# Row gathers of the edge attention counted per tile instead of per pair of tiles, with all engine orders filled anew

## The diff under test

- The number of list places is kept for each tile (`tile_slots`) and not for a pair, and so is the number of indirect DMAs that is issued.
- A table `LIKELY` has a rank for each of the 32 tiles of a half. `LEAST`, two below it and at least 1, is the number of places that are fetched without a test of the tile's number; four more are tested one by one, then a group up to `LEAST` + 8, then the rest. Before, two places went without a test for every pair, and up to ten were tested one by one.
- A batch's gathers are two pieces of the GpSimd order: one per tile, where there had been one for the first three places of both tiles and one for the rest. The scheduler's estimate for a piece follows `LIKELY`.
- `count_due`, which computes on VectorE how many DMAs a batch has to wait for, follows the new cuts.
- `PREFER_A`, `PREFER_C` and `SHARED_AFTER` (when the passes of the shared expert come) have new values throughout, so the order of the tasks on each engine changes in both phases. The tasks themselves stay.

```diff
-SLOT_CUTS = (0, 2, 3, 4, 5, 6, 7, 8, 9, 10, 12, 14, 18, CAP)
-PIECE_AT = (0, 2, 13)
-PIECES_OF_PAIR = len(PIECE_AT) - 1
+LIKELY = 3 * (2,) + 4 * (3,) + 7 * (4,) + 5 * (5,) + 4 * (6,) + 4 * (7,) + (8, 9, 9, 10, 12)
+LEAST = tuple(max(n - 2, 1) for n in LIKELY)
+SINGLES, FEW = 4, 8
+PIECES_OF_PAIR = AT_TILES
...
-def pair_rows(pool, env, room, pair, piece, landed):
-    n = pool.value_load(env.pair_slots[0:1, pair:pair + 1], min_val=0, max_val=CAP)
+def tile_rows(pool, env, room, t, landed):
+    n = pool.value_load(env.tile_slots[0:1, t:t + 1], min_val=0, max_val=CAP)
     def fetch(a, z):
-        for t in (2 * pair, 2 * pair + 1):
-            for j in range(a, z):
-                gather_rows(pool, env, room[:, t % AT_TILES, j, :], env.own_rows[:, t, ROW + j:ROW + j + 1].bitcast(U32), landed)
+        for j in range(a, z):
+            gather_rows(pool, env, room[:, t % AT_TILES, j, :], env.own_rows[:, t, ROW + j:ROW + j + 1].bitcast(U32), landed)
     def fetch_from(cuts):
         if cuts:
             a, z = cuts[0]
             with pool.If(n > a):
                 fetch(a, z)
                 fetch_from(cuts[1:])
-    cuts = list(zip(SLOT_CUTS, SLOT_CUTS[1:]))[PIECE_AT[piece]:PIECE_AT[piece + 1]]
-    if piece == 0:
-        fetch(*cuts.pop(0))
-    fetch_from(cuts)
+    least = LEAST[t % HALF]
+    cuts = [least + k for k in range(SINGLES + 1)] + [least + FEW, CAP]
+    fetch(0, least)
+    fetch_from(list(zip(cuts, cuts[1:])))
...
-    "clear": [(DVE, 8.0)], "begin": [(DVE, 3.5), (ACTE, 0.7), (DVE, 3.5)], "rows": [(POOL, 8.5)], "edge": [(DVE, 3.2)], "fall": [(ACTE, 0.45)], "total": [(DVE, 4.6)], "xin": [(SP, 0.6)],
+    "clear": [(DVE, 8.0)], "begin": [(DVE, 3.5), (ACTE, 0.7), (DVE, 3.5)], "edge": [(DVE, 3.2)], "fall": [(ACTE, 0.45)], "total": [(DVE, 4.6)], "xin": [(SP, 0.6)],
...
+def rows_long(k):
+    return [(POOL, 1.3 * LIKELY[k] + 0.3)]
...
-                    pair_rows(pool, env, R.rows[b % len(R.rows)], b, piece, rows_in[b % len(R.rows)])
+                    tile_rows(pool, env, R.rows[b % len(R.rows)], k, rows_in[b % len(R.rows)])
...
-        pairs = most.rearrange("p (i u) -> p i u", u=2)
-        link(v.tensor_tensor(env.pair_f[:, now], pairs[:, :, 0], pairs[:, :, 1], ALU.max))
-        link(v.tensor_scalar(env.pair_f[:, now], env.pair_f[:, now], float(CAP), None, ALU.min))
-        link(v.tensor_copy(env.pair_slots[:, now], env.pair_f[:, now]))
+        link(v.tensor_scalar(env.tile_f[:, tiles], most, float(CAP), None, ALU.min))
+        link(v.tensor_copy(env.tile_slots[:, tiles], env.tile_f[:, tiles]))
...
-    "r": (5369.0, 1464.0), "res": (-4337.0, -290.0), "rh": (3113.0, 585.0), "rows": (-723.0, 308.0), "save": (-370.0, -426.0), "se": (-742.0, 557.0),
+    "r": (8429.0, 2418.0), "res": (-2938.0, 2726.0), "rh": (2410.0, 1417.0), "rows": (-3169.0, -653.0), "save": (-243.0, 561.0),
...
-SHARED_AFTER = (0, 3, 6, 17, 19, 31, 40, 88)
+SHARED_AFTER = (0, 3, 6, 15, 17, 31, 40, 96)
...
-                    pair_rows(pool, env, R.rows[b % 2], HALF // AT_TILES + b, piece, edge_rows_in[b % 2])
+                    tile_rows(pool, env, R.rows[b % 2], HALF + k, edge_rows_in[b % 2])
```

More of the change, by code:

```diff
@@ L140, in edge_logits @@
     link(v.tensor_scalar(pen, wanted, float(NODES * ROW_STEP), -BIG, ALU.is_ge, ALU.mult))
-    due = dve.value_load(env.rows_due[half][0:1, u, b // len(R.rows):b // len(R.rows) + 1], min_val=16 * AT_TILES * SLOT_CUTS[1], max_val=16 * CAP * HALF // 2)
+    due = dve.value_load(env.rows_due[half][0:1, u, b // len(R.rows):b // len(R.rows) + 1], min_val=16 * AT_TILES * min(LEAST), max_val=16 * CAP * HALF // 2)
     dve.wait_ge(rows_landed[u], due)
@@ L182, in __init__ @@
         self.last_acc = self.take([NT, 16])
-        self.due_f, self.due_step = self.take([1, NT // 2])[:, 0, :], self.take([1, NT // 2])[:, 0, :]
+        self.least, self.over, self.due_f, self.due_step = (self.take([1, NT])[:, 0, :] for n in range(4))
         self.due_sum = [self.take([u, AT_BATCHES // u]) for u in EDGE_ROOMS]
@@ L192, in count_due @@
     v = nc.vector
[L193 to L199, removed]
+    for t in range(0, NT):
+        if t % HALF == 0 or LEAST[t % HALF] != LEAST[t % HALF - 1]:
+            run = len([n for n in LEAST if n == LEAST[t % HALF]])
+            ins = v.memset(L.least[:, t:t + run], float(LEAST[t % HALF]))
+    link(ins)
+    link(v.tensor_tensor(L.over, env.tile_f[:, :], L.least, ALU.subtract))
+    link(v.tensor_scalar(L.due_f, L.over, 0.0, float(SINGLES), ALU.max, ALU.min))
+    link(v.tensor_scalar(L.due_step, L.over, float(SINGLES), float(FEW - SINGLES), ALU.is_gt, ALU.mult))
+    link(v.tensor_tensor(L.due_f, L.due_f, L.due_step, ALU.add))
+    link(v.tensor_tensor(L.due_f, L.due_f, L.least, ALU.add))
+    link(v.tensor_scalar(L.due_step, L.least, -1.0, float(CAP - FEW), ALU.mult, ALU.add))
+    link(v.scalar_tensor_tensor(L.due_step, L.over, float(FEW), L.due_step, ALU.is_gt, ALU.mult))
+    link(v.tensor_tensor(L.due_f, L.due_f, L.due_step, ALU.add))
+    by_tile = L.due_f.rearrange("p (i u) -> p i u", u=AT_TILES)
+    link(v.tensor_tensor(L.due_step[:, 0:NT // AT_TILES], by_tile[:, :, 0], by_tile[:, :, 1], ALU.add))
+    link(v.tensor_scalar(L.due_step[:, 0:NT // AT_TILES], L.due_step[:, 0:NT // AT_TILES], 16.0, None, ALU.mult))
     for h, rooms in enumerate(EDGE_ROOMS):
@@ L534 @@
 PREFER_A = {
[L535 to L542, removed]
@@ L543 @@
-    "nn": (-1202.0, 581.0), "norm0": (2154.0, -1329.0), "norm1": (2279.0, -653.0), "norm2": (2663.0, -310.0), "norm3": (1179.0, 1583.0),
-    "o": (832.0, 1282.0), "ot": (1670.0, -1154.0), "out": (712.0, 1294.0), "own": (-525.0, -2403.0), "prepare": (-665.0, 1136.0),
[5 rows of a table removed]
+    "adjT": (1409.0, 1591.0), "att": (3059.0, 4002.0), "begin": (-2544.0, -2748.0), "c1": (652.0, 314.0), "c2": (-1945.0, -950.0),
+    "clear": (-4069.0, 109.0), "comb": (219.0, -796.0), "count": (99.0, 1350.0), "cv": (2642.0, 821.0), "dist": (1227.0, 186.0),
@@ new lines @@
+    "edge": (4407.0, -1703.0), "encode": (-1062.0, 1327.0), "ends": (-2784.0, -1030.0), "fall": (-1204.0, 804.0), "fetch": (2430.0, 3473.0),
+    "fill": (3662.0, 1393.0), "first": (-1107.0, -3263.0), "fold": (-1171.0, -1064.0), "gate1": (58.0, 821.0), "gate2": (-304.0, 3157.0),
+    "gate3": (3943.0, 2561.0), "gates": (29.0, 224.0), "gb": (-1098.0, 635.0), "ghn": (3210.0, -168.0), "gin": (1444.0, 3755.0),
+    "gt": (-491.0, -174.0), "hh": (1470.0, 855.0), "index": (1531.0, -1992.0), "keep": (793.0, 1248.0), "keys": (4694.0, 279.0),
@@ new lines @@
+    "l0agg": (1305.0, -2525.0), "l0out": (1153.0, -911.0), "last": (-3317.0, -638.0), "lg": (-4701.0, 534.0), "lists": (2674.0, -111.0),
+    "load": (-950.0, 853.0), "loada": (-817.0, -1074.0), "most": (856.0, 1307.0), "msg": (25.0, 437.0), "nmp": (-1359.0, -1764.0),
+    "nn": (-328.0, -579.0), "norm0": (2666.0, -1124.0), "norm1": (1596.0, -637.0), "norm2": (2878.0, -1274.0), "norm3": (2150.0, 2207.0),
+    "o": (817.0, 1450.0), "ot": (2760.0, -2510.0), "out": (2724.0, 1021.0), "own": (-3498.0, -3010.0), "prepare": (-164.0, 1819.0),
@@ L643, in work_a @@
                    "v1": CHUNKS1 * GROUPS, "v2": EXPERTS1 * GROUPS, "res": EXPERTS1 * GROUPS, "own": owns, "last": 1, "clear": 1, "begin": HALVES, "rows": AT_BATCHES * PIECES_OF_PAIR, "edge": AT_BATCHES, "fall": AT_BATCHES, "total": AT_BATCHES, "gates": 1, "xin": XINS})
-    long = lambda n, k: sort_long(units[k]) if n == "sort" else [(DVE, INDEX[k][1])] if n == "index" else LONG_A[n]
+    long = lambda n, k: sort_long(units[k]) if n == "sort" else [(DVE, INDEX[k][1])] if n == "index" else rows_long(k) if n == "rows" else LONG_A[n]
     in_turn = {"y": N0, "weigh": N0, "comb": N0}
@@ L1841, in index_steps @@
     for h in range(HALVES):
-        tiles, now = slice(h * HALF, (h + 1) * HALF), slice(h * HALF // 2, (h + 1) * HALF // 2)
+        tiles = slice(h * HALF, (h + 1) * HALF)
         dve.wait_ge(maxdeg_done, h + 1)
@@ L1877 @@
 LONG = {
-    "rows": [(POOL, 7.5)], "edge": [(DVE, 3.9), (ACTE, 0.4), (DVE, 4.1)], "late": [(POOL, 0.3), (DVE, 19.0), (ACTE, 0.3), (DVE, 13.0)],
+    "edge": [(DVE, 3.9), (ACTE, 0.4), (DVE, 4.1)], "late": [(POOL, 0.3), (DVE, 19.0), (ACTE, 0.3), (DVE, 13.0)],
     "load2": [(SP, 2.0)], "sum": [(DVE, 2.25)], "lift": [(DVE, 2.7), (POOL, 3.2)], "lift_end": [(DVE, 0.3), (ACTE, 3.9)], "climb": [(ACTE, 3.9)], "enter_end": [(DVE, 2.5)],
@@ L1893 @@
 PREFER_C = {
[L1894 to L1901, removed]
@@ L1902 @@
-    "settle": (409.0, -825.0), "settle_end": (899.0, 868.0), "soften": (2618.0, 1044.0), "store": (-1967.0, 56.0), "sum": (-4725.0, -651.0),
-    "take": (1010.0, 2409.0), "xt": (-4171.0, 2182.0)}
-SHARED_AFTER = (0, 3, 6, 17, 19, 31, 40, 88)
+    "adj": (-120.0, 917.0), "agg": (682.0, -388.0), "back": (991.0, 1292.0), "blend": (3125.0, 2862.0), "blend_end": (4416.0, -1613.0),
+    "climb": (593.0, -918.0), "compare": (3056.0, 658.0), "conv": (-822.0, -527.0), "ease": (891.0, 143.0), "ease_end": (-1505.0, 5667.0),
@@ new lines @@
```

(13 more changed lines are left out.)

## The computation

```python
def _L1_ffn_ref(x, W_gat, att_src, att_dst, b_gat, ln_gamma, ln_beta, W1, b1, W2, b2, edge_index):
    h = (x_flat @ W_gat).reshape(M, HEADS, NUM_EXPERTS)
    src = jnp.concatenate([edge_index[0], loops])
    dst = jnp.concatenate([edge_index[1], loops])
    e = jax.nn.leaky_relu(a_src[src] + a_dst[dst], negative_slope=0.2)
    e_max = jax.ops.segment_max(e, dst, num_segments=M)
    ee = jnp.exp(e - e_max[dst])
    denom = jax.ops.segment_sum(ee, dst, num_segments=M)
    msg = h[src] * (ee / (denom[dst] + 1e-16))[:, :, None]
    agg = jax.ops.segment_sum(msg, dst, num_segments=M).reshape(M, HEADS * NUM_EXPERTS) + b_gat
    scores = _layernorm(agg, ln_gamma, ln_beta).reshape(M, HEADS, NUM_EXPERTS).mean(1)
    topk_s, topk_i = jax.lax.top_k(scores.reshape(Bc, Nc, NUM_EXPERTS), TOP_K)
    w = jax.nn.softmax(topk_s, axis=-1)
    for ei in range(NUM_EXPERTS):
        g = jnp.where(topk_i == ei, w, 0.0).sum(-1)
        hh = jax.nn.gelu(x @ W1[ei] + b1[ei], approximate=False)
        out = out + g[..., None] * (hh @ W2[ei] + b2[ei])
```

## The kernel as it stood

| | before |
|---|---|
| median of 3 runs | 2797.84 us (2797.29 to 2801.29) |
| the profiled execution | 2798.21 us, its span 2796.4 us |
| granted TensorE clock, mean | 0.897 |
| busy: TensorE / VectorE / ScalarE / GpSimd | 2234.9 (80%) / 1778.3 (64%) / 1368.1 (49%) / 1307.3 (47%) us |

### One profiled run, no edit

One profiled execution on the slowest core, in us unless ns is written; L12 is line 12 of the kernel. 1 busy time (PEld: TensorE's weight loads), 2 busy tenths in 40 slices (PEclk: granted clock), 3 DMA queues, 4 the chain that ended last, 5 costly groups with the idle time before them and its releaser, 6 DMA issues. The chain is left out here.

```text
span 2796.4 us, 40730 instructions
## 1 busy us (share of the span) xinstructions
PE 2234.9 (80%) x12080; PEld 1656.4 (59%) x12080; DVE 1778.3 (64%) x4734; ACT 1368.1 (49%) x3026; POOL 1307.3 (47%) x1219
## 2 busy tenths in 40 slices
PE   4989898999999897888605156588999989999990
PEld 2544545464555554655405155588988979889880
DVE  5999989777788575333476852766465585744512
ACT  3554647474756553555404053465546545444440
POOL 1011100100010575567755777416737767667776
PEclk9999999998999998999857577799999999999995
DMA  4010104000010214222231212345536554566662
GB/s 154 1 40 1 32 12 96 16 17 20 13 32 1 54 29 124 79 76 77 60 122 50 76 39 72 84 124 146 136 92 161 157 153 129 145 146 168 168 160 74
DMA packets 235651, 233.09 MB, mean 83 GB/s; under 512 B 60877, under 2 KB 185535, under 8 KB 234514
## 3 DMA queue, kind: packets, MB, share of 16 engines
q1 hardware_dynamic: 200626, 184.23, 22.6%
q0 software_dynamic: 34784, 46.03, 8.7%
HBM read 168.22 MB, written 68.45 MB: 85 GB/s over the span
## 5 line engine op out<-in xcount | busy, mean ns | idle before, releaser
L998 POOL TENSOR_TENSOR a_rstd<-a_var,minus_half 128x4 f32<-128x4 f32 x64 | 99.0, 1547 | 828.7 <-DVE a_var L1552 821.6
L2184 POOL DMA_INDIRECT c_slots<-sent,c_tokens_of_slots x340 | 355.4, 1045 | 236.0 <-issue 97.2
L1657 DVE TENSOR_TENSOR room<-room 128x768 f32<-128x768 f32 (+2 forms) x312 | 369.6, 1208 | 31.1 <-ACT room L1394 23.3
L2449 ACT ACTIVATE weights_f<-bank,c_expert 128x256 f32<-128x256 f32 x680 | 277.2, 471 | 207.5 <-PE bank L2230 207.1
L2230 PE MATMUL bank<-c_experts_w,weights_f 128*128 x2720 | 342.7, 281 | 24.1 <-ACT weights_f L2449 22.3
L2230 PEld LDWEIGHTS bank<-c_experts_w,weights_f 128*128 128x128 f32 x2720 | 331.5, 197 | 36.8 <-issue 33.5
L2230 PE MATMUL bank<-c_slots_t,c_expert 128*128 128x256 f32 x1360 | 338.6, 394 | 12.0 <-ACT weights_f L2449 5.4
L2230 PEld LDWEIGHTS bank<-c_slots_t,c_expert 128*128 128x128 f32 x1360 | 254.2, 197 | 48.3 <-issue 15.9
L1028 PE MATMUL bank<-a_h1p,weights_a 128*128 128x512 f32 x544 | 247.2, 605 | 2.3 <-ACT a_dist_exp L1371 2.3
L2646 DVE TENSOR_TENSOR c_made<-bank,c_expert 128x256 f32<-128x256 f32 x170 | 72.1, 424 | 239.0 <-PE bank L2230 221.4
L82 POOL DMA_INDIRECT got_room<-table_dram,own_rows x184 | 192.8, 1048 | 67.0 <-issue 66.7
(11 more groups left out here) (532 smaller groups left out, 4542.0 us busy)
## 6 DMA issues: line engine op xcount, KB each, us to landing
c_expert<-packed_dram SPq DMA_DIRECT2D x170, 322.0 KB, 3.4
made<-c_made SPq DMA_DIRECT2D x170, 128.0 KB
results_dram<-a_results SPq DMA_DIRECT2D x64, 256.0 KB, 2.2
room<-results_dram SPq DMA_DIRECT2D x16, 1024.0 KB, 6.8
room<-in_adj SPq DMA_DIRECT2D x32, 256.0 KB, 5.5
sent<-c_rows_to_send SPq DMA_DIRECT2D x32, 256.0 KB, 3.1
c_slots<-sent,c_tokens_of_slots POOLq DMA_INDIRECT x340
a_adj<-in_adj SPq DMA_DIRECT2D x16, 256.0 KB, 3.1
```

The costliest lines, as they stand in the source:

```text
L998: rstd.did(g_.tensor_tensor(st.rstd[:, :], st.var[:, :], env.minus_half[:, 0:GT], ALU.pow), what, k)
L1657: v.tensor_tensor((dv[:, :, 0, :], other(dv))[j], sv[:, :, 0, :], other(sv), (ALU.min, ALU.max)[j]).then_inc(sort_step, 1)
L2184: pool.indirect_dma_start(out=XS[p.r % S_BUFS][:, j, :], out_offset=None, in_=env.sent_dram[p.q], in_offset=bass.IndirectOffsetOnAxis(ap=T ...
L2449: go(H[p.m % 2][:, c, :], U[c // 2][:, (c % 2) * SLOT:(c % 2 + 1) * SLOT], func, bias=bias).then_inc(hidden, 1)
```

## On the chip

The kernel now needs 1.6% less time.

The changed kernel takes 2753.22 us (median of 4 executions, 2749.05 to 2757.93) against 2799.57 us: a ratio of 0.9838, 95% interval 0.9823 to 0.9853. That is 46 us less, where 21 were forecast.

What follows compares the result with a forecast made beforehand. The prediction took GpSimd to bound the kernel around the change, with TensorE full later. Gathers and count operations gave -12 us, the new orders -9 us: 2798 - 21 = 2777 us, range 2744 to 2806 us.

Steps and rivals of the forecast that it cites:

- Fewer gathers: GpSimd's row gathers: 7 fewer in the first half, about 8 in the second; -12 us, counting operations included.
- Tests cost next to nothing: GpSimd's gather stretch from 1255.28 to 1367.90 us: tests are hidden while gathers are queued; no separate time given.
- The orders: All engines: estimates following the ranks let gathers start earlier and fill TensorE's 51.02 us hole; -9 us, least certain term.
- The premise that GpSimd bounds the kernel: Around the change: GpSimd issues 178 then 184 gathers, one in about 1.30 us, and sets the time.

## Looking back

### Why the time fell by 46 us where 21 were forecast

The attention runs in batches of two tiles: GpSimd issues the row gathers, VectorE makes the scores, ScalarE takes their exponential, and VectorE's sums then free the buffer of rows that a later batch's gathers wait for. ScalarE and TensorE work on another layer in between.

**The main cause** is a wrong number in the scheduler that writes each engine's order. It took every piece of row gathers for 8.5 us, 17 us a batch, and so put the batches' exponentials about 12 tasks apart in ScalarE's order. Early batches have 4 to 8 gathers of 1.3 us. They were fetched in time and then waited for ScalarE's turn, VectorE with them, and GpSimd for the buffers: seven pauses, 31.5 us. With the per-tile counts in place and nothing else new, the kernel takes 2784.4 us, and the pauses stay; with the estimate of the first phase's gathers made true as well, it takes 2763.3 us, and they are gone. The same correction in the old kernel, with its counts, gives 17.5 us. Making the estimate 11 us a piece instead costs 47.6 us with the same gathers.

**The parts**, as differences of medians: counts -12.4 us, estimate in the first phase -21.1, the new preferences there -7.0, the second phase's orders -3.0, which leads from 2796.8 to 2753.2 us. (The kernel before took 2796.8 us beside the first of these runs and 2799.6 us beside the changed kernel; these 2.8 us are the rest of the 46.) They were taken off in that order; the preferences without the new estimate brought 0.9 us, and the second phase's orders with the first phase's old ones made it 3.2 us slower, so the last term is not told from zero.

**Fewer gathers: right in sum.** Seven and nine fewer were issued, where seven and eight had been counted. The forecast's 12 us for them (with 1 us for the count's own operations) measured 12.4 us with the old orders. The halves came out otherwise than forecast: 5.1 us in the first, where 6 to 9 were forecast, and 10.5 us from the second on, where 6 were, by two profiles 15.6 us apart. With the new orders, where the first half's gathers follow without a pause, 17 more of them cost 19.8 us.

**Tests cost next to nothing: right.** The forecast said that tests and value loads are hidden while gathers are queued. With all but one place of a tile tested, the kernel was 5.8 us slower, of which three additional gathers account for some 3.9 (an estimate, 3 x 1.3 us), and the first half's gathers took no longer than before.

**The orders: the step that failed.** The forecast gave them 9 us, because better estimates would let the gathers start earlier and fill TensorE's idle 51 us between the phases. They are worth 31.2 us (2784.4 to 2753.2), and by another way. The first gather starts at 1103.0 against 1105.0 us, and TensorE's idle time mostly moves: 14 us ahead of the second phase's first matmul, but 65 us soon after, where there were 37. What went is the wait inside the first half. The premise that GpSimd bounds the kernel there was wrong up to 1255 us: VectorE and ScalarE held it up. The old profile showed it: the gathers of the first half had 91.2 us of idle time labelled issue, and 178 of the usual 0.30 us are 53. The forecast looked at the stretch from 1255 us on, where the gathers run without a pause, and took it for the whole stage. Of the 38 us more, most are the seven pauses between 1153 and 1255 us, the last of which, 2.35 us, stands in the very row it quoted; nearly all of the rest is a wait ahead of the first gather, which the change leaves (6.0 us after it, 7.9 before).

**What carries the pace.** With only the 16 exponentials moved in ScalarE's order, all pauses of the first half vanish and its last gather starts at 1331.1 us, as with the new estimate (with the old orders it is 1357.6 us), but only 8.2 of the 21.1 us arrive at the end. VectorE's order, changed too, adds 1 us. The place of the gates' exponential behind the last batch is 6 us more by the traces, though it was not moved alone: it was answered 6.2 us after the request instead of 0.2. The rest of that gap, some 6 us of 11.8, was not traced to an instruction. It builds up in steps of 1.6 to 2.6 us along the same order of instructions, and TensorE's mean clock in a window of 100 us was 0.91 of full speed there against 0.97; whether the order brings that clock is not shown. The Trainium skill says, in PSUM — Partial Sum Buffer, section Engine vs sequencer instructions, that the queues of ScalarE, VectorE and GpSimd are strict FIFO; the traces agree, with VectorE waiting 147.6 us in all for exponentials that stood behind other activations.

### What to carry to other kernels

Where a static scheduler writes each engine's order, an estimate in it is a pace on the chip: equal distances between tasks whose work differs in length are the sign, and the engine behind them shows it as a wait. Correct the estimates from a trace before searching for preferences (here the preferences brought 0.9 us before the correction and 7.0 us after it), and err neither way: 8.5 us a piece cost 21 us, and half of the true length cost 95 us. When idle time is labelled issue, take its usual amount per instruction times the count from the sum, and look at each large wait that is left: here 31.5 us of it were waits for another engine.

### What the runs showed that was not expected

- A batch's exponential too early in ScalarE's order was dearer than any too late that was tried. With gathers taken for 0.65 us each the kernel took 2858.2 us, 94.9 us above the one with the true estimate; with 11 us a piece, nearly four times too long for the first tiles, it took 68.7 us more than that one. With the short estimate the second half's first gather came 96 us later (1494.3 against 1398.0 us), though the first half's last one came only 15 us later (1346.0 against 1331.1 us). ScalarE stood 83.9 us at exponentials whose scores were not ready, and TensorE's matmuls waited 136.6 us for activations of one line where they had waited 56.9.
- A row gather of 128 rows keeps GpSimd for 1.00 us in the median and 0.30 us of issue. In the first half of the changed kernel all 170 gathers behind the first keep to these 0.30 us, with branches and value loads among them; its rows land 2.5 us after issue in the median. The Trainium skill says, in Perfetto Trace Analysis, section DMA Instruction — SWDGE (GPSIMD), that the profiled end of such an instruction is the end of descriptor generation and not of the data's movement; the trace agrees, since 1.00 us of busy time goes with 2.5 us to landing.
